# DLRM tower with a CIN on eight cores: constants as uint8 at the head of the loads, filter loads in another order

### What is the reference?

```python
e = jnp.stack([tbl_0[ids[:, 0]], ..., tbl_31[ids[:, 31]]], axis=1)      # (1024, 32, 32)
prev, outs = e, []
for W in (filter_0, filter_1):         # (1, 32*32, 128) and (1, 32*128, 128)
    z = jnp.einsum('bhd,bmd->bhmd', e, prev)
    b, h, m, d = z.shape
    cur = jax.nn.relu(jnp.einsum('bpd,pn->bnd', z.reshape(b, h * m, d), W[0]))
    prev = cur
    outs.append(cur)
z = jnp.sum(jnp.concatenate(outs, axis=1), axis=-1)
h = jnp.concatenate([z.reshape(1024, -1), dense_ctx], axis=1)
h = jnp.maximum(h @ W_top1 + b_top1, 0.0)
h = jnp.maximum(h @ W_top2 + b_top2, 0.0)
y = h @ W_top3
```

### What does the change do?

The constants, a matrix of zeros and ones of 128 x 1,076, are stored as uint8 (538 KB become 134.5 KB) and ScalarE widens them on the chip, into `rounded` and a new float32 tile `fixed`. ScalarE's queue issues `w0` only once the row numbers have landed. The first group of `w1` is issued by SyncE once `w0` has landed, and the other seven once chunk 0 is gathered, all ahead of the first `spread`. ScalarE's table load and the rounding of the constants move ahead of the work on `w0`. The rounding and the subtraction of the first two groups of `w1` move from ahead of chunk 0's spreading to behind its products, that of the third on ScalarE behind the products of the chunk's second half.

```diff
--- before.py
+++ after.py
@@ -33,6 +33,7 @@
 F32 = mybir.dt.float32
 F32R = mybir.dt.float32r
 I32 = mybir.dt.int32
+U8 = mybir.dt.uint8
 
 P = 128
 NCORES = 8
@@ -61,7 +62,7 @@
 WARM = 20
 FIRST_WARM = 5
 KEEP_WARM = (4, 2, 1)
-F1_EARLY = 3
+F1_EARLY, F1_FIRST = 3, 1
 F1_POOL = (3, 4, 5, 6, 7)
 F1_AT = {4: 0, 5: 2, 6: 9, 7: 12}
 
@@ -160,20 +161,21 @@
 
         w1_raw = sb("w1_raw", [P, F, N])
         w0_raw = sb("w0_raw", [P, 2 * TILES0 + 1, N])
-        consts_raw = sb("consts_raw", [P, C_ALL])
-        rounded = sb("rounded", [P, C_IDENT], F32R)
+        consts_raw = sb("consts_raw", [P, C_ALL], U8)
+        rounded = sb("rounded", [P, C_ROW], F32R)
+        fixed = sb("fixed", [P, C_ALL - C_ROW])
         f1h = sb("f1h", [P, F, N], F32R)
         f1l = sb("f1l", [P, F, N], F32R)
         f0h = sb("f0h", [P, TILES0, N], F32R)
         f0l = sb("f0l", [P, TILES0, N], F32R)
         f16 = sb("f16", [P, N], F32R)
-        ident = consts_raw[:, C_IDENT:C_ALL]
-        row_of_col = consts_raw[:, C_ROW + HEAD_ROWS - GATHERS:C_ROW + HEAD_ROWS]
+        ident = fixed[:, C_IDENT - C_ROW:]
+        row_of_col = fixed[:, HEAD_ROWS - GATHERS:HEAD_ROWS]
 
         def head_row(c):
 
-            at = C_ROW + (LAST - 1 - c) * GATHERS
-            return consts_raw[:, at:at + HEAD_ROWS]
+            at = (LAST - 1 - c) * GATHERS
+            return fixed[:, at:at + HEAD_ROWS]
 
         w0a, w0b, w16 = w0_raw[:, 0:TILES0], w0_raw[:, TILES0:2 * TILES0], w0_raw[:, 2 * TILES0]
 
@@ -299,8 +301,11 @@
 
             sp.dma_start(rows_sb[:], rows).then_inc(rows_in, 16)
             sp.dma_start(consts_raw[:], consts).then_inc(const_in, 16)
+            sp.wait_ge(f0_in, 16)
+            for g in f1_order[:F1_FIRST]:
+                sp.dma_start(w1_raw[:, w1_group(g)], w1[:, w1_group(g)]).then_inc(f1_in[g], 16)
             sp.wait_ge(gathered[0], 16 * GATHERS)
-            for g in f1_order[F1_EARLY:]:
+            for g in f1_order[F1_FIRST:]:
                 sp.dma_start(w1_raw[:, w1_group(g)], w1[:, w1_group(g)]).then_inc(f1_in[g], 16)
             for c in range(1, CHUNKS):
                 spread(c)
@@ -506,26 +511,24 @@
                     elif i == LAST_KEEP:
                         keep_turned_z1()
 
+            act.wait_ge(zeros, 1)
+
+            nc.scalar.activation(y_sb[:], emb_h[0:1, 0:BC].bitcast(F32), ACT.Relu).then_inc(functions_in, 1)
+            act.wait_ge(rows_in, 16)
             act.dma_start(w0_raw[:], w0).then_inc(f0_in, 16)
-            for g in f1_order[:F1_EARLY]:
-                act.dma_start(w1_raw[:, w1_group(g)], w1[:, w1_group(g)]).then_inc(f1_in[g], 16)
-            act.wait_ge(zeros, 1)
-
-            nc.scalar.activation(y_sb[:], emb_h[0:1, 0:BC].bitcast(F32), ACT.Relu).then_inc(functions_in, 1)
 
             def high_f1(n):
                 hs = w1_group(f1_order[n])
                 act.wait_ge(f1_in[f1_order[n]], 16)
                 nc.scalar.activation(f1h[:, hs], w1_raw[:, hs], ACT.Copy).then_inc(f1_hi, 1)
 
+            act.wait_ge(const_in, 16)
+            nc.scalar.activation(rounded[:], consts_raw[:, 0:C_ROW], ACT.Copy).then_inc(consts_ready, 1)
+            nc.scalar.activation(fixed[:], consts_raw[:, C_ROW:C_ALL], ACT.Copy).then_inc(consts_ready, 1)
             act.wait_ge(f0_in, 16)
             nc.scalar.activation(f16[:], w16, ACT.Copy).then_inc(f0_hi, 1)
             act.wait_ge(f0_sum, 1)
             nc.scalar.activation(f0h[:], w0a, ACT.Copy).then_inc(f0_hi, 1)
-            act.wait_ge(const_in, 16)
-            nc.scalar.activation(rounded[:], consts_raw[:, 0:C_IDENT], ACT.Copy).then_inc(consts_ready, 1)
-            for n in range(2):
-                high_f1(n)
             act.wait_ge(functions_in, 1)
             act.wait_ge(warmed, 1)
             act.wait_ge(gathered[0], 16 * GATHERS)
@@ -541,14 +544,15 @@
                 round_tile(0, item)
             round_16(0)
             keep_ecol(0)
-            for n in range(2, F1_EARLY):
+            for n in range(2):
                 high_f1(n)
             round_tile(1, 0)
             round_c0(0)
             for item in range(1, TILES0):
                 round_tile(1, item)
             round_16(1)
-            high_f1(F1_EARLY)
+            for n in range(2, F1_EARLY + 1):
+                high_f1(n)
             for c in range(CHUNKS):
                 iteration(c)
 
@@ -708,7 +712,6 @@
                 nc.vector.tensor_tensor(f1l[:, hs], w1_raw[:, hs], f1h[:, hs].bitcast(F32),
                                         ALU.subtract).then_inc(f1_lo, 1)
 
-            low_f1(0)
             dve.wait_ge(warmed, 1)
             dve.wait_ge(gathered[0], 16 * GATHERS)
             for k in (2, 3):
@@ -721,7 +724,6 @@
                 own = (slice(k * F, (k + 1) * F), slice(k * P, (k + 1) * P))
                 nc.vector.tensor_tensor(emb_l[own], emb[k * F:(k + 1) * F, 0], emb_h[own].bitcast(F32),
                                         ALU.subtract).then_inc(first_dve, 1)
-            low_f1(1)
             for item in range(TILES0):
                 product(0, item)
             product(1, 0)
@@ -730,9 +732,11 @@
                 if item not in POOL_LO[0]:
                     sub(0, item)
             lo_16(0)
+            low_f1(0)
             for item in range(1, TILES0):
                 product(1, item)
             low_c0(0)
+            low_f1(1)
             product_16(1)
             for item in range(TILES0):
                 if item not in POOL_LO[1]:
@@ -865,7 +869,7 @@
                 one = pe.matmul(ring[:, n % RING], emb_h[:, 0:P], emb_h[:], start=True, stop=True)
             one.then_inc(warmed, 1)
 
-            pe.wait_ge(consts_ready, 1)
+            pe.wait_ge(consts_ready, 2)
             pe.wait_ge(first_act, 2)
             pe.wait_ge(first_dve, 2)
             places = [SPREADS - 1, *range(SPREADS - 1)]
@@ -937,7 +941,7 @@
 
 def layout_constants():
 
-    out = np.zeros((P, C_ALL), np.float32)
+    out = np.zeros((P, C_ALL), np.uint8)
     k, col = np.arange(P)[:, None], np.arange(P)[None, :]
     takes = [(col // SHIFTS + t * SHIFTS + col % SHIFTS) % F for t in range(TILES0)]
     takes += [(col + 16 * x) % F for x in range(2)] + [col // SHIFTS]
```

More of the change, by code:

```diff
@@ L507, in iteration @@
                         keep_turned_z1()
-            act.dma_start(w0_raw[:], w0).then_inc(f0_in, 16)
-            for g in f1_order[:F1_EARLY]:
-                act.dma_start(w1_raw[:, w1_group(g)], w1[:, w1_group(g)]).then_inc(f1_in[g], 16)
             act.wait_ge(zeros, 1)
             nc.scalar.activation(y_sb[:], emb_h[0:1, 0:BC].bitcast(F32), ACT.Relu).then_inc(functions_in, 1)
+            act.wait_ge(rows_in, 16)
+            act.dma_start(w0_raw[:], w0).then_inc(f0_in, 16)
             def high_f1(n):
```

### Where does the old version spend its time?

How to read it: one execution, slowest core, us unless ns; L and a number is a source line. 1 busy time by engine, 2 the same in 40 slices (tenths; PEclk the granted TensorE clock), 3 DMA queues, 4 the chain that set the end, 5 groups by cost and what they waited for, 6 DMA issues and landing times.

```text
span 273.7 us, 3842 instructions; the slowest of 8 cores (267.5 to 273.7 us)
## 1 busy us (share of the span) xinstructions
PE 253.2 (93%) x1021; PEld 195.3 (71%) x1021; DVE 217.7 (80%) x591; ACT 202.8 (74%) x678; POOL 157.4 (57%) x123
## 2 busy tenths in 40 slices
PE   7269989968899989999899999999999999999997
PEld 6157867855688757886588858886888778868685
DVE  1349989755997697889887998889787978598991
ACT  2427897449968797779768986899589977997821
POOL 0753858337546925693639553971277136869840
PEclk9959889979988999889998899889988998999999
DMA  6471714993897187737845595739581257120000
GB/s 137 158 180 46 219 64 104 301 238 104 176 227 172 33 218 179 147 61 177 216 87 110 120 233 105 148 58 257 124 159 29 48 86 147 27 51 0 0 2 0
DMA packets 19417, 33.86 MB, mean 124 GB/s; under 512 B 2242, under 2 KB 8772, under 8 KB 19396
## 3 DMA queue, kind: packets, MB, share of 16 engines
q0 software_dynamic: 7856, 15.21, 31.6%
q1 hardware_dynamic: 10964, 17.04, 20.4%
q10 hardware_dynamic: 576, 1.38, 1.9%
HBM read 18.02 MB, written 0.92 MB: 69 GB/s over the span
## 4 chain that ended last, share of the span: by engine, by line
PE 62%; DVE 15%; DMA 10%; ACT 8%; issue 2%; POOL 2%; DVEq 0%; ACTq 0%; POOLq 0%
PE ring L826 16%; PE ring L828 15%; PE ring L827 15%; DVE acc_dve L636 7%; DMA acc_pool<-scaled_t 6%; DVE prod L580 5%; PE acc L807 3%; PE misc L775 2%; DMA rows_sb<-in_rows 2%; ACT acc_pool L473 2%; ACT scaled_t L473 2%; PE acc L801 2%; PE acc L802 2%; DVE lo L586 1%; ACT acc_dve L473 1%
## 5 line engine op out<-in xcount | busy, mean ns | idle before, releaser
L636 DVE SCALAR_TENSOR_TENSOR acc_dve<-ring,ecol,acc_dve 128x128 f32<-128x128 f32 x448 | 125.0, 341 | 31.5 <-PE ring L828 26.3
L473 ACT ACTIVATE scaled_t<-ring,ecol 128x128 f32<-128x128 f32 x384 | 114.0, 397 | 38.1 <-PE ring L828 30.1
L826 PE MATMUL ring<-f1l,c0h 128*128 128x512 f32 x256 | 108.3, 423 | 2.2 <-DVE acc_dve L636 2.1
L827 PE MATMUL ring<-f1h,c0h 128*128 128x512 f32 x256 | 105.6, 413 | 0.0
L828 PE MATMUL ring<-f1h,c0l 128*128 128x512 f32 x256 | 105.6, 412 | 0.0
L347 POOL DMA_DIRECT2D acc_pool<-scaled_t x35 | 36.4, 1041 | 70.4 <-ACT scaled_t L473 55.5
L826 PEld LDWEIGHTS ring<-f1l,c0h 128*128 128x128 f32 x256 | 51.6, 202 | 23.0 <-DVE acc_dve L636 6.0
L828 PEld LDWEIGHTS ring<-f1h,c0l 128*128 128x128 f32 x256 | 51.8, 202 | 11.4
L827 PEld LDWEIGHTS ring<-f1h,c0h 128*128 128x128 f32 x256 | 51.9, 203 | 10.1
L349 POOL TENSOR_TENSOR acc_pool<-acc_pool,scaled_t 128x1024 f32<-128x1024 f32 (+2 forms) x28 | 51.6, 1844 | 9.1 <-DMA acc_pool<-scaled_t 5.0
L473 ACT ACTIVATE acc_pool<-ring,ecol 128x128 f32<-128x128 f32 x128 | 44.4, 446 | 0.0
(11 more groups left out here) (111 smaller groups left out, 183.6 us busy)
## 6 DMA issues: line engine op xcount, KB each, us to landing
acc_pool<-scaled_t POOLq DMA_DIRECT2D x21, 512.0 KB, 5.1
eshift<-scratch SPq DMA_DIRECT2D x28, 256.0 KB, 6.1
e<-scratch SPq DMA_DIRECT2D x21, 256.0 KB, 3.7
acc_pool<-scaled_t POOLq DMA_DIRECT2D x14, 256.0 KB, 8.4
w_raw<-in_w SPq DMA_DIRECT2D x5, 256.0 KB, 4.6
scratch<-emb SPq DMA_DIRECT2D x14, 64.0 KB
w_raw<-in_w ACTq DMA_DIRECT2D x3, 256.0 KB, 8.7
w_raw<-in_wt SPq DMA_DIRECT2D x1, 768.0 KB
```

What stands on the lines that cost most here:

```text
L473: one = nc.scalar.activation(into, ring[:, bank, x * N:(x + 1) * N], ACT.Copy, scale=ecol[:, c, k * F + h + x:k * F + h + x + 1])
L636: nc.vector.scalar_tensor_tensor(out=acc, in0=t, scalar=e, in1=acc, op0=ALU.mult, op1=ALU.add).then_inc(mac_done, 1)
L826: pe.matmul(o, ch, f1l[:, h:h + HPB], start=True, stop=False)
L827: pe.matmul(o, ch, f1h[:, h:h + HPB], start=False, stop=False)
```

### What were the times without the change?

| | |
|---|---|
| median of 3 runs | 276.09 us (274.98 to 276.32) |
| the profiled execution, its own time | 276.0 us |
| its span in the profile, slowest core (core 4) | 273.7 us |
| spans of the eight cores | 267.5 to 273.7 us |
| granted TensorE clock, cores 0 to 3 and 4 to 7 | 0.974 to 0.987 and 0.905 to 0.920 |
| PE busy | 253.2 us (93%) |
| DVE busy | 217.7 us (80%) |
| ACT busy | 202.8 us (74%) |
| POOL busy | 157.4 us (57%) |

### Faster or slower?

Run time went down by 0.54%.

The kernel after the change takes 274.04 us (median of 19 runs) against 275.8 us before (19 runs beside them): a ratio of 0.9946, 95% interval 0.9925 to 0.9967, so 1.5 us faster by that ratio (the two medians lie 1.8 us apart). Forecast were 3.0 us. Some runs, one of the 19 after the change (285.25 us) among them, fell in a slower state of the chip; all ratios and mean spans here leave such runs out.

What follows compares the result with a forecast made beforehand. One chain was taken to bound the first 40 us: row numbers land, GpSimd gathers chunk 0, TensorE spreads it. Terms: -2.8 + 0.6 - 2.0 + 1.2 = -3.0 us, so 273.1 us, range 270.6 to 276.0.

Steps and rivals of the forecast that it cites:

- Row numbers 2.8 us earlier: Kernel start: with uint8 constants the row numbers need at most 3.3 us instead of 6.15, so every gather starts 2.8 us earlier.
- The gathers lose 0.6 us to w0 and w1: Chunk 0's gathers: they now share the DMA engines with w0 and one group of w1, giving back 0.6 us.
- The clock gives 2.0 us: Chunk 0's 14 spreading matmuls: started near 13 us, part or all meet the high clock; at most 2.8 us, 2.0 counted.
- The moved roundings and subtractions cost 1.2 us: Busy stretch of ScalarE and VectorE: rounding two groups of w1 adds 1.0 us, VectorE's subtractions 0.2 us.
- The gain should last to the end: After the start: TensorE is busy nearly throughout, so the 3.0 us gain should last to the end.

### Why the prediction had the direction right and the size twice too large

The main cause of the measured outcome: chunk 0 is gathered 2.9 us earlier and its first second-layer matmul comes 3.0 us earlier (24.75 to 21.77 us, medians of the eight cores), because the row numbers land 3.35 us earlier; but in the changed kernel the pace from the middle of chunk 0 on is set by the data of chunk 1, and their spread starts only 0.65 us earlier (21.03 to 20.38 us). By the 17th of chunk 0's 32 banks (bank 16, counted from 0) the median core is level with before (41.09 against 40.96 us). The kernel gains 1.5 us at the end, not 3, and that is a gain of the slowest core: where the changed kernel was run once more beside the kernel before, the mean span of the eight cores fell by 0.4 us only (269.45 to 269.04).

- **Row numbers 2.8 us earlier.** Right in size, 3.35 us were measured. The account behind it was half wrong. It named the saved bytes of the constants beside `w0` and `w1`. With the uint8 constants alone in the kernel before, the row numbers came at 6.24 us against 6.20, and the kernel was 0.5% slower. So it must be the delayed issue of `w0` and `w1` that frees them, by elimination: that delay was not run alone.
- **The gathers lose 0.6 us to w0 and w1.** About right: 3.35 us at the row numbers, 2.94 us when chunk 0 is there.
- **The clock gives 2.0 us.** This term failed. Spreading started at 11.2 us instead of 16 on the slowest core, and there the clock fell between 12 and 13 us (mean 0.67 in that stretch, 0.50 from 13 us on), with only the first matmuls at the high level; the others started 0.43 us apart as before. From chunk 0's first copy to the first second-layer matmul it took 10.8 us after the change and 10.5 before (medians; two cores that kept the high clock took 9.3). The prediction read the mean clock of 0.89 from 10 to 15 us on one core of the kernel before, core 4, whose clock fell between 13 and 14 us (0.95 in that stretch), and took that moment as fixed. On core 7 of the same trace it fell from 11 to 12 us (0.56). The Trainium skill's page "TensorE: Matmul & The Clock Gate", part 1, says that the window the chip watches is free-running and that the point of transition varies for that reason; the trace agrees that it varies, here by over 2 us between two cores. With 32 dummy matmuls instead of 20, which did hold the clock high for the whole spreading (0.23 us apart), the first second-layer matmul came 0.7 us earlier than in the changed kernel, but the first of chunk 1 no earlier (59.0 against 58.5 us), and the kernel took 274.73 us, 1.0018 of before, where the changed one took 0.9946. So no gain of it arrived at the end; what made that kernel slower than the changed one is open.
- **The moved roundings and subtractions cost 1.2 us.** A real cost in the kernel before: with them alone moved it took 276.84 us, 0.92% more (0.55 to 1.29%). After the change they delay bank 8 (27.94 us with them in idle gaps, 29.55 without), but not the time: with them in the gaps the kernel took 274.25 us beside 273.52. They hide behind the wait for chunk 1's data, which is 4.3 us instead of 2.0 in VectorE's median with them in the gaps. Where those data came earlier, the same edit took 1.05 us off the mean core (267.71 to 266.66), though nothing clear off the slowest.
- **"The gain should last to the end".** This step failed most. The prediction saw TensorE busy nearly throughout and concluded that a lead is kept. It looked at no row of the second chunk's gather. The last DMA of that gather is issued 3.73 us earlier now, but from that issue to the start of the spread it takes 7.9 us instead of 4.7, since seven groups of `w1` travel beside it where five did, and start sooner: with three of the seven hardly loaded it takes 5.5 us. VectorE then waits for that spread, 0 to 5.0 us on the eight cores with a median of 1.7 and 5.0 on the slowest, against a median of 0 before, in program order ahead of its work on the ring. The Trainium skill's page "DMA: Bandwidth & Descriptors", section "Queues, rings and completion order", says that each DMA engine takes turns among the queues that have work for it, packet by packet; the longer landing beside more `w1` traffic agrees with it.

That the sum of the terms, 3.0 us, is also the lead measured at the first second-layer matmul is luck: 2.0 us of it were to come from the clock and did not, and 1.2 us for the moved work were not yet paid there.

How firmly is this shown? In nine profiled executions of eight kernels, eight cores each, bank 16 starts 20.3 us after the start of chunk 1's spread, with a standard deviation of 0.7 us, while bank 0 lies anywhere from 19 to 28 us. The kernel with three groups of `w1` held back behind the spread is left out of this: there bank 16 came 27.0 to 28.3 us after the spread, as ScalarE waited for a group of `w1`. The rule is thus one of the kernels that had all of `w1` in time. And in the kernel before and the two made from it, spread and bank 0 move together and VectorE waits little (medians of 0 to 0.9 us), so they do not tell the two apart. The six executions with the early row numbers do: a straight fit to their 48 cores gives bank 16 = 0.90 x spread + 0.02 x bank 0 + 21.9 us. For the end no fit serves: to all nine it gives the last bank = 0.99 x spread + 0.23 x bank 0 + 231.6 us (remaining deviation 1.7 us), hence -1.3 us for the change's medians of -0.65 and -2.98 us, but the median last bank of these two executions moved by 0.02 us.

A fit is no experiment, though. The experiment is the kernel with three groups of `w1` hardly loaded, which computes another result: spread 1.8 us earlier, bank 0 unmoved, bank 16 1.2 us earlier, VectorE's wait 0.3 us instead of 2.0, time 272.47 us beside 273.52. At bank 16 that is clear. In the whole time the intervals against before (0.9833 to 0.994, and 0.9924 to 0.999) still touch, but the mean core is 1.3 us ahead (267.71 against 269.04, standard errors 0.25 and 0.21). How much of that comes through the spread, and how much through 0.77 MB less of traffic, was not separated.

Left open: why the slowest core gained more than the mean one. In the profiled execution before, the row numbers took 4.3 to 4.7 us to land on four cores and 6.0 to 6.4 on the other four, and those four were late at bank 16 as well (41.9 to 42.8 us against 39.1 to 40.0); after the change all eight took 1.7 to 2.5 us. That was seen, not tested. Open too is why the moved work costs as much as 2.2 us in the kernel before, where bank 16 is only 0.6 us late. The loss appears between banks 28 and 32 (8.4 us instead of 5.7 in the median), where an accumulating DMA and the tower's weights share the engines; that too was seen, not tested. Holding the last `w1` groups back behind the first spread was tried and is no way out: 279.28 us, with a group landing 11.4 us after its issue and ScalarE waiting 10.7 us for it.

### What carries over to other kernels?

An earlier start is kept only if everything the next stage waits for comes earlier too. So for a change at the head, follow one point per stage through the trace (first bank, eighth, sixteenth; first transfer of the next chunk) and ask of each which transfer or engine releases it, and whether the change moves that one. And price a moved piece of work in the kernel it moves in: here the same roundings cost 0.9% in one kernel and nothing that its time shows in the other.

### What did the runs show of the hardware?

A group of `w1` of 256 KB, issued behind the seven reads of the spread from DRAM, landed 11.4 us after its issue on one core, where the five groups issued in a row ahead of the spread had a median of 4.6 us in the kernel before (core 4), and eight, seven of them in a row, 9.1 us after the change (core 7). So a transfer's size did not tell its landing here. Nor was it the volume alone: while the late group was under way, the mean share of busy DMA engines was 0.92 from 25 to 28 us and 0.99 to 31 us, but 0.32 and 0.25 in the two stretches from 31 to 37 us. Why it took so long is not shown.

The row numbers, 32 KB, landed in 4.3 to 6.4 us beside `w0`, `w1` and 538 KB of constants, in 4.4 to 6.3 us with 134.5 KB of constants in their place, and in 1.7 to 2.5 us with `w0` and `w1` not yet issued (eight cores of one execution each).
